# Decoder layer with eight experts: order of the work between the last attention and expert 1

**Profile.** How to read it: one execution, slowest core, us unless ns; L and a number is a source line. 1 busy time by engine, 2 the same in 40 slices (tenths; PEclk the granted TensorE clock), 3 DMA queues, 4 the chain that set the end, 5 groups by cost and what they waited for, 6 DMA issues and landing times.

```text
span 730.5 us, 12180 instructions
## 1 busy us (share of the span) xinstructions
PE 697.7 (96%) x4092; PEld 609.0 (83%) x4092; DVE 451.9 (62%) x885; ACT 310.0 (42%) x505; POOL 374.3 (51%) x412
## 2 busy tenths in 40 slices
PE   4999998999999899979999999999999999999996
PEld 2679876878887689869999999999999999999995
DVE  5674456555656756547657666666756656756755
ACT  1445334644444634333444345344434533534430
POOL 5634325545554535635745844834845745655521
PEclk9999999999999899999999999999999999999999
DMA  8255027646562003600220220220220220211001
GB/s 307 69 191 139 2 90 178 173 120 202 160 163 67 1 1 132 245 0 19 69 87 1 85 86 0 86 86 0 86 86 0 86 67 19 86 36 51 1 0 51
DMA packets 41717, 60.81 MB, mean 83 GB/s; under 512 B 9832, under 2 KB 31208, under 8 KB 41296
## 3 DMA queue, kind: packets, MB, share of 16 engines
q1 hardware_dynamic: 41680, 60.33, 27.2%
HBM read 51.37 MB, written 8.94 MB: 83 GB/s over the span
## 4 chain that ended last, share of the span: by engine, by line
PE 73%; DVE 3%; DMA 2%; POOL 2%; ACT 1%; issue 1%; SPq 0%; DVEq 0%
PE bank L1573 23%; PE bank L1942 19%; PE bank L1917 17%; PE bank L1741 3%; PE bank L1699 2%; PE bank L1715 2%; DMA raw<-down 2%; PE bank L1655 2%; PE bank L1725 2%; DVE x L1058 1%; ACT prob L813 1%; PE bank L1882 1%; PE bank L1617 0%; PE bank L1750 0%; PE bank L1853 0%
## 5 line engine op out<-in xcount | busy, mean ns | idle before, releaser
L674 POOL TENSOR_TENSOR wlo<-raw,whi 128x512 fp32r<-128x512 f32 x28 | 37.9, 1353 | 149.0 <-ACT whi L963 149.0
L985 ACT ACTIVATE hhi<-hidw 128x896 fp32r<-128x896 f32 x56 | 53.2, 949 | 117.9 <-PE bank L1942 117.9
L1573 PE MATMUL bank<-qhl,whi 128*128 128x448 f32 x352 | 102.0, 371 | 1.3 <-ACT sg L934 1.2
L1446 DVE TENSOR_TENSOR hidw<-bank,sg 128x448 f32<-128x448 f32 x112 | 69.6, 622 | 41.1 <-PE bank L1573 41.1
L1437 DVE TENSOR_TENSOR sg<-bank,kept 128x448 f32<-128x448 f32 x112 | 69.2, 618 | 39.6 <-PE bank L1917 39.4
L1454 DVE TENSOR_TENSOR hlo<-hidw,hhi 128x896 fp32r<-128x896 f32 x56 | 66.0, 1178 | 43.2 <-ACT hhi L985 43.2
L1216 DVE CUSTOM_DVE_ANT_0 scored<-bank,mbias 112x375 f32<-112x375 f32 x128 | 65.1, 546 | 32.6 <-PE bank L1699 30.7
L1942 PE MATMUL bank<-hhi,wlo 128*128 128x448 f32 x228 | 83.7, 367 | 0.0
L1942 PE MATMUL bank<-hlo,whi 128*128 128x448 f32 x228 | 83.4, 366 | 0.0
L1942 PE MATMUL bank<-hhi,whi 128*128 128x448 f32 x228 | 83.3, 366 | 0.0
L1573 PEld LDWEIGHTS bank<-qhl,whi 128*128 128x128 f32 x352 | 66.2, 190 | 8.2 <-issue 2.3
(11 more groups left out here) (228 smaller groups left out, 1623.4 us busy)
## 6 DMA issues: line engine op xcount, KB each, us to landing
keys<-k_dram SPq DMA_DIRECT2D x48, 188.0 KB, 3.4
raw<-gate SPq DMA_DIRECT2D x16, 512.0 KB, 4.6
raw<-up SPq DMA_DIRECT2D x16, 512.0 KB, 5.5
raw<-down SPq DMA_DIRECT2D x16, 512.0 KB, 6.2
k_dram<-khl SPq DMA_DIRECT2D x16, 376.0 KB, 3.3
cwb<-cw_dram SPq DMA_DIRECT2D x1, 3584.0 KB, 11.2
qm<-q_dram SPq DMA_DIRECT2D x48, 56.0 KB, 2.8
wsq<-square SPq DMA_DIRECT2D x4, 512.0 KB, 10.3
```

The costliest lines, as they stand in the source:

```text
L674: pool.tensor_tensor(down_pair(wlo, n), down_raw(n), down_pair(whi, n).bitcast(F32), ALU.subtract).then_inc(d_lo, 1)
L985: act.activation(hhi[:, c, :].rearrange("p (h t) -> p h t", h=2), hidw[:, 2 * c:2 * c + 2, :], ACT.Copy)\
L1446: dve.tensor_tensor(hidw[:, k, :], bank[:, 2 + k % 2, 0:HALF], sgs[n % 2][:, (C11, C12, C21, C22)[k], :], ALU.mult).then_inc(block_out, 1)
L1573: last = mm(o, w, m, start=i == 0, stop=i == n - 1)
```

**Starting point.**

- time, median of 3: 729.56 us (728.32 to 730.3)
- the profiled execution: time, span: 732.47 us, 730.5 us
- mean granted TensorE clock: 0.989
- PE busy: 697.7 us (96%)
- DVE busy: 451.9 us (62%)
- ACT busy: 310.0 us (42%)
- POOL busy: 374.3 us (51%)
- chain that ended last: PE 73%, DVE 3%, DMA 2%, POOL 2%, ACT 1%

**Task.**

```python
x = x + recurrent_block(layernorm(x))          # 8 sequences of 112 tokens, 256 features
x = x + cross_attention(layernorm(x), context, mask)   # 16 heads, 375 context rows a sequence
hidden = layernorm(x)
router_probs = softmax(einsum('bsh,he->bse', hidden, w_router))
gate_weights = softmax(einsum('bsh,he->bse', hidden, w_gating) / 0.1)
g = einsum('bsh,ehf->ebsf', hidden, w_gate)     # 8 experts, 1024 hidden features
u = einsum('bsh,ehf->ebsf', hidden, w_up)
expert_out = einsum('ebsf,efh->ebsh', silu(g) * u, w_down)
cw = router_probs * gate_weights
cw = cw / (sum(cw, axis=-1, keepdims=True) + 1e-09)
x = x + einsum('ebsh,bse->bsh', expert_out, cw)
```

**Modification.** SyncE issues the loads of the first half of expert 1's weights ahead of its wait for the routing weights; the second half stays behind. In the last sequence of the attention, ScalarE rounds chunk 0 ahead of the exponentials instead of behind two of them, and empties the transposed tokens (`turn_out(7, ...)`) behind two exponentials instead of ahead of them; GpSimd subtracts chunk 0 ahead of two other additions, and waits for the normalization of sequences 4 to 6 (`norm_ready` 6) before it subtracts chunks 1 and 2. In expert 0, GpSimd forms the block sums of expert 1's first pair ahead of the low part of chunk 7, and ScalarE rounds that pair's gate and up weights one chunk sooner, ahead of the silu of chunk 5. On TensorE the second part of a down product is cut in its two token halves, which stand between later block products than before.

```diff
--- before.py
+++ after.py
@@ -458,16 +458,20 @@
                     read_q(b + 2)
 
 
+            def load_second(s):
+
+                at(sp, w_hi, 4 * s + 4)
+                at(sp, w_lo, 4 * s + 4)
+                load_experts(1, s)
+
+            load_second(0)
             sp.wait_ge(cwT_ready, 1)
             sp.dma_start(cw_dram, cwT[:, :]).then_inc(out_cw, 16)
             sp.wait_ge(out_cw, 16)
             sp.dma_start(cwb[:, :, :].rearrange("p e t -> p (e t)"),
                          cw_dram.rearrange("e t -> (e t)").partition_broadcast(P)).then_inc(in_cw, 16)
 
-            for s in range(2):
-                at(sp, w_hi, 4 * s + 4)
-                at(sp, w_lo, 4 * s + 4)
-                load_experts(1, s)
+            load_second(1)
             with sp.Fori(2, E) as e:
                 for s in range(2):
                     sp.wait_ge(d_lo, NPAIR * (e - 2) + 2 * s + 2)
@@ -597,13 +601,14 @@
                     split_context(b + 2)
                 if b + 1 < B:
                     mask_bias(b + 1)
+                if b == B - 1:
+                    split_low(0, 0)
                 if b:
                     add_attention(b - 1)
                 if b + 1 < B:
                     add_value_bias(b + 1)
                 if b == B - 1:
                     rsqrt(3, 0)
-                    split_low(0, 0)
                 weigh_rows(b, 1)
 
             def split_low(e, n):
@@ -617,6 +622,7 @@
             for b in range(B):
                 attend(b)
             rsqrt(3, 1, LN3_PARTS[1])
+            pool.wait_ge(norm_ready, 6)
             for n in range(1, LEAD):
                 split_low(0, n)
             rsqrt(3, 2, LN3_PARTS[2])
@@ -628,12 +634,6 @@
                     at(pool, y_out, KB * e + m + 1)
                     at(pool, acc_done, KB * e + m)
                     pool.tensor_tensor(acc[:, m, :], acc[:, m, :], yw[:, m, :], ALU.add).then_inc(acc_done, 1)
-
-            for n in range(LEAD, NF):
-                split_low(0, n)
-                if n == LEAD:
-                    pool.wait_ge(o_out, B)
-                    link(pool.memset(acc[:, :, :], 0.0))
 
             def weight_sums(e, n, first=False):
 
@@ -674,7 +674,13 @@
                 pool.tensor_tensor(down_pair(wlo, n), down_raw(n), down_pair(whi, n).bitcast(F32),
                                    ALU.subtract).then_inc(d_lo, 1)
 
+            split_low(0, LEAD)
+            pool.wait_ge(o_out, B)
+            link(pool.memset(acc[:, :, :], 0.0))
+            for n in range(LEAD + 1, NF - 1):
+                split_low(0, n)
             weight_sums(1, 0, True)
+            split_low(0, NF - 1)
             low_gate(1, 0)
             low_up(1, 0)
             weight_sums(1, 1)
@@ -868,15 +874,14 @@
                     weighted_out(b - 1)
                 if b and one_more:
                     value_out(b + 1, 0)
+                if not one_more:
+                    split_high(0, 0)
                 exps(b, 0)
                 if b == 1:
                     ln2(BH)
                 exps(b, 1)
-                if one_more:
-                    if b:
-                        value_out(b + 1, 1)
-                else:
-                    split_high(0, 0)
+                if b and one_more:
+                    value_out(b + 1, 1)
                 exps(b, 2)
                 if b and one_more:
                     value_out(b + 1, 2)
@@ -893,7 +898,6 @@
                     key_high(b + 2, 0)
                 if not one_more:
                     split_high(0, 1)
-                    turn_out(7, x3T[:, :, half(0)])
                 if b == 1:
                     ln2(B - 1)
                     turn_out(5, x1T[1][:, 0, :])
@@ -901,6 +905,8 @@
                 exps(b, 4)
                 if b == 1:
                     turn_out(6, x1T[1][:, 1, :])
+                if not one_more:
+                    turn_out(7, x3T[:, :, half(0)])
                 exps(b, 5)
 
             for b in range(B):
@@ -1010,11 +1016,11 @@
                     split_high(0, 6)
                 if n == 4:
                     split_high(0, 7)
+                    high_gate(1, 0)
+                    high_up(1, 0)
                 if n == 5:
                     act.wait_ge(xt_float, 1)
                     act.activation(xthi[:, :, :], hidw[:, :, :], ACT.Copy).then_inc(xt_high, 1)
-                    high_gate(1, 0)
-                    high_up(1, 0)
                 if n == 6:
                     high_gate(1, 1)
             keep_m1(1, 0)
@@ -1870,18 +1876,18 @@
                 if halves[-1] == 1:
                     ins.then_inc((g_done, u_done)[j], 1)
 
-            def expert_down(e, n, parts=range(KB)):
+            def expert_down(e, n, parts=range(KB), halves=range(2)):
                 at(pe, h_split, 8 * e + n + 1)
                 if n == 0:
                     at(pe, y_out, KB * e)
                 wh, wl = chunk(whi, n % RING, 2), chunk(wlo, n % RING, 2)
                 for m in parts:
                     ms = slice(m * P, (m + 1) * P)
-                    for h in range(2):
+                    for h in halves:
                         for i, (w, a) in enumerate(((wh, hhi), (wh, hlo), (wl, hhi))):
                             ins = mm(bank[:, 4 + 2 * m + h, 0:HALF], w[:, ms], a[:, n % 2, half(h)],
                                      start=n == 0 and i == 0, stop=n == NF - 1 and i == 2)
-                if parts[-1] == KB - 1:
+                if parts[-1] == KB - 1 and halves[-1] == 1:
                     ins.then_inc(chunk_used, 1)
 
             def last_down():
@@ -2002,7 +2008,7 @@
                     expert_down(0, n - 1)
             n = NF - 1
             gate_up(0, n, 0)
-            expert_down(0, n - 2, parts=(0,))
+            expert_down(0, n - 2, (0,))
             at(pe, silu_ready, NF)
             pe.wait_ge(xt_ready, 1)
             pe.wait_ge(g_lo, 2)
@@ -2012,9 +2018,11 @@
             gate_product(2, 1, 0)
             gate_up(0, n, 1, (1,))
             gate_product(3, 1, 0)
-            expert_down(0, n - 2, parts=(1,))
-            for k in range(4, NM):
-                gate_product(k, 1, 0)
+            gate_product(4, 1, 0)
+            expert_down(0, n - 2, (1,), (0,))
+            gate_product(5, 1, 0)
+            gate_product(6, 1, 0)
+            expert_down(0, n - 2, (1,), (1,))
             at(pe, h_float, NF)
             with pe.Fori(1, E - 1) as e:
                 expert(e, True)
```

**Predicted.** TensorE was taken as the limit except for three stops at expert 0's end. Gains of 1.23 + 2.92, 1.3, 0.5 and 0.5 us, together about 6.5, gave 729.6 - 6.5 = 723.1 us, between 720.5 and 727.0.

**Outcome.** The edit saved 0.96% of the run time.

The kernel with the change takes 721.78 us in the median of four runs (720.96 to 723.53); the kernel before takes 729.08 us beside it (728.32 to 730.3). The ratio is 0.9904, with a 95% interval of 0.9891 to 0.9916: 7.3 us less. The forecast was 723.1 us, so 6.5 us less than the 729.56 us known then.

A forecast was written before the change was run, and what follows sets the result against it.

The forecast's parts named there:

- the issue is 13.3 us sooner: Loads of the first half of expert 1's weights: could be asked for some 13 us sooner, landing before the routing weights leave.
- The two stops behind the silus: TensorE at the end of expert 0: waits of 1.23 and 2.92 us behind ScalarE's silu, from late weights, would go.
- The low clock behind the 2.92 us stop: TensorE from 314.70 to 327.00 us: granted clock 0.87, costing 1.6 us, of which 1.3 us was counted as gain.
- The stop behind the block sums: TensorE at the end of expert 0: its 1.07 us wait for sums on VectorE would shrink to about 0.5, gaining 0.5 us.
- In the last sequence 0.5 us would be gained: Last attention sequence: with GpSimd held back, three normalization tiles would take 1.75 us instead of 2.30, gaining 0.5 us.
- The way to a slower kernel: Last sequence: moved work delays exponentials and third normalization, low clock costs 4 us, experts give back 1.23 us: 732.3 us; slower 0.04.

**Why the prediction was right, and where its terms were off.**

The kernel became 7.3 us faster (729.08 to 721.78 us, ratio 0.9904); 723.1 us had been forecast, with a gain of 6.5 us. The main cause is the place of one group of transfers in SyncE's queue. Before, the first half of expert 1's weights was issued behind the routing transfers, at 285.53 us, and arrived at 300.55 us. GpSimd's block sums waited for it, ScalarE's roundings waited for the sums, the silus stood behind the roundings in ScalarE's order, and TensorE waited for the silus. After, it was issued at 268.41 us and had landed by 276.1 us. Counted from the copy of the routing weights, the issue is 13.3 us sooner, as forecast, and another 7.4 us come from the transfer itself (6.7 us from the last issue to landing instead of 14.07), which no longer runs right behind the broadcast of the routing weights. With only these loads moved ahead of the routing transfers the kernel took 723.90 us (0.9936); with only these loads moved back in the changed kernel it took 727.19 us (0.9973). All of the change but the part in the last attention sequence gave 723.03 us, that part alone 728.22 us; the kernel before took 729.14 us beside these four.

Point by point:

- **The two stops behind the silus, 1.23 and 2.92 us, would go: right.** Neither stands in the trace after. From the copy of the routing weights to the first block product it takes 27.77 us instead of 32.31, 4.54 us less where 4.15 had been counted. The bracketed idle time counts from a matmul's end as the profile shows it, and matmuls that follow each other start 0.20 us apart but last 0.36, so by these rows each stop costs about 0.16 us more than its bracket.
- **The low clock behind the 2.92 us stop would cost 1.3 us: right.** With the loads alone moved, the order of TensorE's work from the first block product to expert 1 is the old one, and it took 9.63 us at a granted clock of 1.00, against 11.02 us: 1.39 us. In three profiled kernels the longest stop (2.92 us in the kernel before, 2.85 us with the last sequence alone changed, 3.28 us with the loads moved back) was followed by some 3 us at a granted clock near 0.50, the lower of the two levels, 1.2 GHz instead of 2.4. The stops of 1.23 us before and of 0.80 us with the loads alone moved were followed by 1.00. The Trainium skill, in "TensorE: Matmul & The Clock Gate", section "HAM oscillation — how this bites in real kernels", describes a wait that lets the clock fall so that the work behind it starts slow; these traces agree, with matmuls lasting 0.57 us directly behind the 2.92 us stop and 0.36 us where none stood. Behind the 3.28 us stop the first 0.9 us of work still ran at 0.99, and only then came 3.30 us at 0.50.
- **The stop behind the block sums would shrink from 1.07 to about 0.5 us, 0.5 us gained: right in the gain, too low in the stop.** The stop is 0.71 us, 0.36 us less, and the stretch from the first block product to expert 1 takes 9.18 us after the whole change, instead of 9.63 with the loads alone moved: 0.45 us. The 0.09 us beside the stop are not traced.
- **In the last sequence 0.5 us would be gained, because GpSimd is held back and three tiles take 1.75 instead of 2.30 us: the size was about right, by luck, and the step was not.** The part in the last sequence alone gave 0.9 us (ratio 0.9985, interval 0.9973 to 0.9997); the interval from ScalarE's first maximum of that sequence to its copy of the routing weights took 43.02 us against 43.59 and 43.86 us in two kernels with the old order, 0.6 to 0.8 us less. But the three tiles fell to 1.06 us and four others from 2.33 to 1.38 us, far more than that. The rest went back into two things that the forecast left out. The transposed tokens are now emptied behind two exponentials, so VectorE stands idle for 1.08 us and TensorE for 0.60 us; with the emptying put back the interval was 42.16 us. And the held-back subtraction now runs beside VectorE's split of the tokens, 2.45 us instead of 1.72. Without GpSimd's wait the tiles took 2.29 us again and the interval was yet 0.41 us shorter, 42.61 us in one trace: by that trace the wait gained nothing, though two traces of the same order differ by 0.27 us and the times don't resolve it (ratio 0.9924 without the wait, interval 0.9901 to 0.9946). So the gain comes from what else moved in that sequence: without the wait TensorE's stops were 0.60 and 0.83 us, against 0.51, 0.99 and 1.14 us in the old order. The 0.51 us stop, behind the four tiles, is gone; the chunk 0 work out of their way is the likeliest part, but it was not run by itself.
- **The way to a slower kernel, a low clock lasting behind the last sequence: did not come.** The granted clock was 1.00 there after the change. It was also 1.00 in two kernels with the old order, while the profiled execution of the kernel before had 0.55 from 250 to 257 us and took 732.47 us, with a median of 729.14 us over 20 other runs, one of them as long (732.65 us). So the low clock was one execution's, worth 2.6 to 2.9 us (46.48 against 43.59 and 43.86 us), and the forecast did well not to count it as a gain.

The terms measured in the traces are 4.54 + 1.39 + 0.45 us on the expert side and 0.6 to 0.8 us in the last sequence, 7.0 to 7.2 us for the 7.3 us measured. The forecast was 0.8 us short mostly by the two stops, counted by their brackets, and by the last sequence.

The sooner sums and roundings and the halved down product are worth about 1.4 us by the traces once the weights are there, 0.9 us between the medians (723.90 and 723.03 us). With the loads alone moved, the second stop was still 0.80 us, and 0.97 us lay between that kernel (28.74 us from the copy of the routing weights to the first block product) and the full change (27.77 us); the other 0.45 us is that of the third point. Without the early weights they turned two stops into one of 3.28 us, and the low clock moved behind it.

The stretched instructions show GpSimd and VectorE slowing each other. VectorE's four tiles took 2.33 us beside GpSimd's subtraction and 1.38 us alone. A block sum of 0.46 us on GpSimd took 2.12 us in the kernel before, from 303.23 to 305.35 us, while VectorE's subtraction of the token sums ran from 302.75 to 305.03 us; after the change one took 2.24 us beside the same subtraction. The Trainium skill, in "SBUF — State Buffer", section "SBUF: two separate sides", says that the two share a port pair, which one of them holds for a whole instruction when VectorE's instruction has two inputs in SBUF or runs in a two-port mode. The block sum agrees: it ends 0.32 us after VectorE's subtraction, which reads two tiles of SBUF.

**What to carry to other kernels.**

A queue that works in order makes each transfer as late as the wait in front of it: look at when the buffer of a load came free, not only at when its data is used, and issue the load ahead of waits that it doesn't share. Where one engine prepares data for later and also feeds the bottleneck now, late data stops the bottleneck through that engine's order. TensorE's own rows here named only ScalarE's silu; the load stood in the chain of waits, as 14.07 us of `raw<-down`. When GpSimd work is moved out of VectorE's way, ask what it runs beside afterwards, and compare intervals between fixed events rather than spans when one execution has had a low clock.

**What the hardware showed unexpectedly.**

- The same order of work ran at a granted clock of 0.55 in one execution (250 to 257 us) and at 1.00 in others: 2.6 to 2.9 us on a span of 730 us, without any change in code up to there. TensorE's last two stops before it were 0.98 and 1.13 us in the execution with the low clock, and 0.99 and 1.14 us in one that kept 1.00.
- VectorE's normalization of three tiles took 1.06 us alone and 2.29 us beside a GpSimd subtraction, more than double; the forecast had taken 1.75 us for the undisturbed one, since the four tiles that it was scaled from were disturbed too.
- A stop of TensorE costs about 0.16 us more than the idle time in its bracket: a matmul of 448 columns is shown lasting 0.36 us, but the next one starts 0.20 us after it did.
- The low clock followed a stop at once in two traces (2.92 and 2.85 us) and 0.9 us into the work in a third (3.28 us); each time it lasted some 3 us.
